# Graph attention kernel, layer 3: the slope of heads 1 and 3 moved from ScalarE to GpSimd

## The diff under test

In layer 3 the tiles of heads 1 and 3 no longer have a `prelu` on ScalarE. GpSimd takes max(4 x row, source) in one instruction, the row having been scaled by ALPHA/4 when ScalarE copied it, and adds the mask in a second one (`bend`), into one of three buffers. VectorE's `mask` then reads the row and this tile. The rows of heads 1 and 3 of graph 1 are now copied to SBUF, that of head 2 is not. GpSimd's adjacency sum and first residual sums wait until VectorE has made graph 0's four blocks of bias. All of `STARTS` and `ENGINES` is new (left out below): order and choice of engine change in every stage.

```diff
@@ -74,11 +74,12 @@
     "split_rest": {VECTOR: 0.36}, "split_lo": {VECTOR: 0.36}, "rel_masks": {VECTOR: 0.6}, "relout_out": {VECTOR: 0.45},
     "masks": {VECTOR: 1.4}, "h3_out": {VECTOR: 0.52},
     "pv2": {VECTOR: 1.14}, "pv3_out": {VECTOR: 1.41}, "block_norm": {VECTOR: 0.27},
-    "rstd": {GPSIMD: 0.75}, "block_rstd": {GPSIMD: 0.65}, "residual0": {GPSIMD: 2.6},
+    "bend": {GPSIMD: 2.1}, "rstd": {GPSIMD: 0.75}, "block_rstd": {GPSIMD: 0.65}, "residual0": {GPSIMD: 2.6},
     "residual1": {GPSIMD: 0.7}, "residual2": {GPSIMD: 0.7}}
 HOP = 0.2
 WARMING = 7
 HELD = 3
+BENT, BENT_DEEP = (1, 3), 3
 PARTS = 3 * HALVES
 WARM_GAP, WARM_SHARE, WARM_COST = 0.8, 0.5, 0.215
 
@@ -101,19 +102,19 @@
         rstd = add("block_rstd", b, (n, c), before, ("block_rstd", b, (n, c - 1)) if c else None)
         return add("block_norm", b, (n, c), rstd, ("block_norm", b, (n, c - 1)) if c else None)
 
-    last_score, last_mask, masked0 = None, None, []
+    last_score, last_mask, masked0, bent = None, None, [], []
     for b in range(BATCH):
         def of_last(stage, n):
             return (stage, b - 1, n) if b else None
 
 
-        add("residual0", b, 0)
+        add("residual0", b, 0, ("allow", 0, C - 1))
         if b == 0:
             biased = []
             for c in range(C):
                 biased.append(add("allow", b, c, biased[-1] if c else None))
         else:
-            biased = [add("bias0", b, 0, add("adj_sum", b, 0))] * C
+            biased = [add("bias0", b, 0, add("adj_sum", b, 0, ("allow", 0, C - 1)))] * C
         if b == 0:
             for g in range(GROUPS):
                 for side in range(2):
@@ -218,8 +219,14 @@
             for h in range(H3):
                 tile = (3, b, h, c)
                 held_back = ("mask", 1, (2, 1, 0, C - 1)) if b == 0 and c >= HELD else None
-                mask = add("mask", b, tile, target_rows[h], mask, held_back)
-                leaky = add("prelu", b, tile, mask, *scores)
+                if h in BENT:
+                    free = bent[-BENT_DEEP] if len(bent) >= BENT_DEEP else None
+                    leaky = add("bend", b, tile, target_rows[h], free, held_back, ("masks", b, 0), *scores)
+                    leaky = mask = add("mask", b, tile, target_rows[h], mask, held_back, leaky)
+                    bent.append(mask)
+                else:
+                    mask = add("mask", b, tile, target_rows[h], mask, held_back)
+                    leaky = add("prelu", b, tile, mask, *scores)
                 four.append(add("evac", b, tile, add("turn", b, tile, add("exp", b, tile, leaky))))
             summed = add("sum3", b, c, *four, *scores)
             rows = add("pv3T", b, c, add("pv3", b, c, summed))
@@ -281,7 +288,7 @@
 
 def copied(b, n):
 
-    return b == 0 or n == H3
+    return b == 0 or n - 1 in BENT
 
 
 def gat_opens(stage, b, n):
...
@@ -444,6 +451,8 @@
 TILES = [tile for _engine, stage, _b, tile in SCHEDULE if stage == "mask"]
 NUMBER = {tile: t for t, tile in enumerate(TILES)}
 
+GAT_TILES = [tile for tile in TILES if tile[0]]
+BENT_TILES = [NUMBER[tile] for tile in GAT_TILES if tile[0] == 3 and tile[2] in BENT]
 ON_DVE = {(stage, NUMBER.get(n, (b, n))) for engine, stage, b, n in SCHEDULE if engine == VECTOR}
 
 WORK, GAT = USES
...
         bias2, bias3 = bias0, adj_s
         V = each("V", [P, C * H0, 2 * DH])
+        bent = sb("bent", [P, BENT_DEEP, N])
         masked, probs = sb("masked", [P, DEEP, N + 4]), sb("probs", [P, DEEP, N])
         probsT = sb("probsT", [P, TURNED_DEEP, C, P])
...
         masked_done, sloped, exp_done, turned = sem("masked_done"), sem("sloped"), sem("exp_done"), sem("turned")
         evac_act, evac_dve = sem("evac_act"), sem("evac_dve")
+        bend_made = sem("bend_made")
         acc_done, acc_out = sem("acc_done"), sem("acc_out")
         ln_var, ln_rstd, ln_out = by_half("ln_var"), by_half("ln_rstd"), by_half("ln_out")
...
@@ -717,6 +728,7 @@
             load_adj(adj_s[1][:], adj[1], adj_loaded)
             load_adj(adjT_s[1][:], adjT[1], adjT_loaded)
             pool.wait_ge(pool_const, 3 + 2 * BATCH)
+            pool.wait_ge(bias0_ready, C)
 
             def adj_sum_step(b, _n):
 
@@ -769,6 +781,21 @@
                 pool.wait_ge(*ln_rows(b, 2, chunks_of(half).stop - 1))
                 add_row(b, half, y0, w["relb"])
 
+            def bend_step(b, t):
+
+                _layer, _b, h, c = TILES[t]
+                k = BENT_TILES.index(t)
+                to = bent[:, k % BENT_DEEP, :]
+                pool.wait_ge(st3_ready[b], HALVES)
+                pool.wait_ge(*gat_taken(b, f"targets{h + 1}"))
+                pool.wait_ge(masks_ready[b], 2)
+                if k >= BENT_DEEP:
+                    pool.wait_ge(masked_done, BENT_TILES[k - BENT_DEEP] + 1)
+                nc.gpsimd.tensor_scalar(to, targets[b][:, h, :], 4.0, st3[b][:, c, h:h + 1], ALU.mult, ALU.max)\
+                    .then_inc(bend_made, 1)
+                pool.wait_ge(bend_made, 2 * k + 1)
+                nc.gpsimd.tensor_tensor(to, to, bias3[b][:, c, :], ALU.add).then_inc(bend_made, 1)
+
             def augment_step(_b, _n):
 
                 pool.wait_ge(prep_ready, 1)
@@ -776,7 +803,7 @@
                 nc.gpsimd.tensor_copy(w["w2x"], wa_s[:, 0:2]).then_inc(augmented, 1)
                 nc.gpsimd.tensor_copy(w["w3x"], wa_s[:, 2:2 + 2 * H3]).then_inc(augmented, 1)
 
-            steps = {"adj_sum": adj_sum_step, "augment": augment_step, "residual0": residual0_step, "residual1": residual1_step, "residual2": residual2_step,
+            steps = {"bend": bend_step, "adj_sum": adj_sum_step, "augment": augment_step, "residual0": residual0_step, "residual1": residual1_step, "residual2": residual2_step,
                      "rstd": rstd_step, "block_rstd": block_rstd_step}
             for stage, b, n in steps_of(GPSIMD):
                 steps[stage](b, n)
@@ -1124,7 +1151,10 @@
                     nc.scalar.activation(probs[:, t % DEEP, :], masked[:, t % DEEP, 0:N], ACT.Exp, bias=negmax[:, t:t + 1],
                                          scale=-1.0).then_inc(exp_done, 1)
                 else:
-                    act.wait_ge(sloped, t - TILES0 + 1)
+                    if t in BENT_TILES:
+                        act.wait_ge(masked_done, t + 1)
+                    else:
+                        act.wait_ge(sloped, sum(TILES0 <= k <= t and k not in BENT_TILES for k in range(len(TILES))))
                     col = den_column(tile)
                     nc.scalar.activation(probs[:, t % DEEP, :], masked[:, t % DEEP, 0:N], ACT.Exp,
                                          bias=masked[:, t % DEEP, N:N + 1], scale=-1.0, accum_out=den[tile[1]][:, col:col + 1]).then_inc(exp_done, 1)
@@ -1190,7 +1220,9 @@
 
                 if b:
                     act.wait_ge(*made(b, f"rel{R - 1}"))
-                gat_copy(b, f"targets{n}", targets[b][:, n - 1, :])
+                ps, read = gat_take(b, f"targets{n}")
+                nc.scalar.activation(targets[b][:, n - 1, :], ps[:], ACT.Copy, scale=ALPHA / 4 if n - 1 in BENT else 1.0)\
+                    .then_inc(read, 1)
 
             def wh_out_step(b, half):
                 ps, read = gat_take(b, f"wh{half}")
@@ -1310,11 +1342,11 @@
                 if layer == 0:
                     dve.wait_ge(scores_done, t + 1)
                     dve.wait_ge(bias0_ready, C + 1 if b else c + 1)
-                    src, bias, scale, least = score_bank(t)[:], bias0[b], -SCALE, negmax[:, t:t + 1]
+                    src, bias, scale, least = score_bank(t)[:], bias0[b][:, c, :], -SCALE, negmax[:, t:t + 1]
                 elif layer == 2:
                     dve.wait_ge(masks_ready[b], 1)
                     dve.wait_ge(targets_done, b + 1)
-                    src, bias, scale = row_bank[:], bias2[b], -1.0
+                    src, bias, scale = row_bank[:], bias2[b][:, c, :], -1.0
                 else:
                     dve.wait_ge(masks_ready[b], 2)
                     if copied(b, h + 1):
@@ -1323,10 +1355,14 @@
                     else:
                         dve.wait_ge(rows3_done[h], 1)
                         src = rows3[h][:]
-                    bias, scale = bias3[b], -1.0
+                    bias, scale = bias3[b][:, c, :], -1.0
+                    if t in BENT_TILES:
+                        k = BENT_TILES.index(t)
+                        dve.wait_ge(bend_made, 2 * k + 2)
+                        bias, scale = bent[:, k % BENT_DEEP, :], -4.0
                 if t >= DEEP:
                     dve.wait_ge(exp_done, t - DEEP + 1)
-                nc.vector.tensor_tensor_reduce(out=masked[:, t % DEEP, 0:N], in0=src, in1=bias[:, c, :], scale=scale,
+                nc.vector.tensor_tensor_reduce(out=masked[:, t % DEEP, 0:N], in0=src, in1=bias, scale=scale,
                                                scalar=BIG, op0=ALU.add, op1=ALU.min, accum_out=least)\
                     .then_inc(masked_done, 1)
 
```

(18 more changed lines are left out.)

## What the kernel has to compute

```python
def _L3_gnn_ref(node_feats, adj_matrix, W, b, a):
    ...
    h = (node_feats @ W.T + b).reshape(Bb, Nn, Hh, Cc)
    a_src, a_dst = (a[:, :Cc], a[:, Cc:])
    l_src = jnp.einsum('bihc,hc->bih', h, a_src)
    l_dst = jnp.einsum('bjhc,hc->bjh', h, a_dst)
    logits = jax.nn.leaky_relu(l_src[:, :, None, :] + l_dst[:, None, :, :], ALPHA)
    logits = jnp.where(adj_matrix[..., None] == 1, logits, NEG_INF)
    probs = jax.nn.softmax(logits, axis=2)
    out = jnp.einsum('bijh,bjhc->bihc', probs, h)
    return out.reshape(Bb, Nn, Hh * Cc)
```

## Baseline

| | before |
|---|---|
| median of 3 runs | 209.49 us (208.52 to 226.19) |
| the profiled execution's own time | 209.29 us |
| span of its slowest core | 207.5 us (cores 204.4 to 207.5) |
| granted TensorE clock, by core | 0.962 to 0.983 |
| busy: PE, DVE, ACT, POOL | 180.8, 175.4, 155.8, 51.3 us |
| chain that ended last | PE 34%, DVE 27%, ACT 17%, issue 14% |
| busy tenths of DVE, 40 slices | 0597999889899999996566999999799799799963 |
| busy tenths of ACT | 2177996599988998949315982399999989999930 |
| busy tenths of POOL | 7900199200102032240021344300200540000121 |

### Its profile

One profiled execution on the slowest core, in us unless ns is written; L12 is line 12 of the kernel. 1 busy time (PEld: TensorE's weight loads), 2 busy tenths in 40 slices (PEclk: granted clock), 3 DMA queues, 4 the chain that ended last, 5 costly groups with the idle time before them and its releaser, 6 DMA issues.

```text
span 207.5 us, 5243 instructions; the slowest of 8 cores (204.4 to 207.5 us)
## 1 busy us (share of the span) xinstructions
PE 180.8 (87%) x1780; PEld 133.4 (64%) x1793; DVE 175.4 (85%) x533; ACT 155.8 (75%) x325; POOL 51.3 (25%) x79
## 2 busy tenths in 40 slices
PE   7969999699999999999999997999898986867650
PEld 2337566378788878846788794656776755645540
DVE  0597999889899999996566999999799799799963
ACT  2177996599988998949315982399999989999930
POOL 7900199200102032240021344300200540000121
PEclk9999999699999999999999999999999999699885
DMA  5999802898000000000000000000000001000002
GB/s 117 189 158 191 243 14 98 118 220 246 5 5 0 3 2 0 6 3 0 0 3 0 0 0 5 0 0 3 2 3 2 3 0 38 0 3 3 3 0 63
DMA packets 7002, 9.07 MB, mean 44 GB/s; under 512 B 704, under 2 KB 5952, under 8 KB 6976
## 3 DMA queue, kind: packets, MB, share of 16 engines
q1 hardware_dynamic: 4352, 5.71, 10.8%
q0 software_dynamic: 2336, 2.63, 8.3%
q10 hardware_dynamic: 288, 0.39, 0.9%
HBM read 9.52 MB, written 1.31 MB: 52 GB/s over the span
## 4 chain that ended last, share of the span: by engine, by line
PE 34%; DVE 27%; ACT 17%; issue 14%; DMA 3%; POOL 2%; DVEq 1%; ACTq 0%; POOLq 0%
PE tr_ps L855 12%; DVE masked L1329 7%; ACT probs L1129 6%; ACT masked L1186 5%; PE work_ps L991 4%; PE acc_ps L868 4%; DMA adjT_s<-adjT_in 3%; PE work_ps L971 3%; PE scores_ps L900 3%; ACT probsT L1134 2%; ACT probs L1124 2%; DVE stats L1363 2%; PE scores_ps L908 1%; DVE probsT L1335 1%; PE scores_ps L868 1%
## 5 line engine op out<-in xcount | busy, mean ns | idle before, releaser
L855 PE MATMUL tr_ps<-ident,probs 128*128 128x128 f32 x416 | 63.6, 285 | 10.5 <-ACT probs L1129 7.2
L855 PEld LDWEIGHTS tr_ps<-ident,probs 128*128 128x128 f32 x416 | 48.6, 145 | 29.3 <-ACT probs L1129 13.1
L1124 ACT ACTIVATE probs<-masked,negmax 128x512 f32<-128x512 f32 x64 | 44.1, 722 | 5.8 <-DVE negmax L1329 5.4
L1134 ACT ACTIVATE probsT<-tr_ps 128x512 f32<-128x512 f32 x64 | 37.2, 593 | 8.4 <-PE tr_ps L855 8.3
L753 POOL TENSOR_TENSOR rstd<-mv,half_neg 128x2 f32<-128x2 f32 x16 | 13.2, 824 | 84.3 <-DVE mv L1366 84.3
L1329 DVE CUSTOM_DVE_ANT_0 masked<-scores_ps,bias 128x512 f32<-128x512 f32 x46 | 30.3, 685 | 4.1 <-PE scores_ps L908 1.5
L1129 ACT ACTIVATE probs<-masked 128x512 f32<-128x512 f32 x40 | 28.7, 717 | 1.9
L1335 DVE COPY probsT<-tr_ps 128x512 f32<-128x512 f32 x40 | 27.2, 686 | 3.4 <-PE tr_ps L855 3.2
L991 PE MATMUL work_ps<-wide,y_parts 128*128 128x512 bf16 x92 | 23.1, 379 | 0.7 <-DVE y_parts L1454 0.5
L1186 ACT ACTIVATE masked<-masked,st 128x513 f32<-128x513 f32 x32 | 22.1, 713 | 0.7 <-DVE masked L1329 0.7
L760 POOL TENSOR_TENSOR rstd<-mv,half_neg 128x1 f32<-128x1 f32 x16 | 9.9, 621 | 46.3 <-DVE mv L1374 46.3
(11 more groups left out here) (219 smaller groups left out, 334.6 us busy)
## 6 DMA issues: line engine op xcount, KB each, us to landing
stack<-parts_d SPq DMA_DIRECT2D x8, 192.0 KB, 6.7
rest_s<-rest_w_in SPq DMA_DIRECT2D x1, 901.0 KB, 9.7
parts_d<-scratch SPq DMA_DIRECT2D x6, 128.0 KB, 2.7
more_s<-more_w_in SPq DMA_DIRECT2D x1, 578.0 KB, 9.1
adj_s<-adj_in POOLq DMA_DIRECT2D x1, 512.0 KB, 10.1
adjT_s<-adjT_in POOLq DMA_DIRECT2D x1, 512.0 KB, 15.2
x_s<-x_in SPq DMA_DIRECT2D x2, 256.0 KB, 9.8
stack<-parts_d SPq DMA_DIRECT2D x4, 128.0 KB, 6.9
```

What stands on the lines that cost most here:

```text
L855: ins = nc.tensor.transpose(tr[t % 2][:, c * P:(c + 1) * P], probs[:, t % DEEP, c * P:(c + 1) * P], ident[:])
L1124: nc.scalar.activation(probs[:, t % DEEP, :], masked[:, t % DEEP, 0:N], ACT.Exp, bias=negmax[:, t:t + 1], scale=-1.0).then_inc(exp_done, 1)
L1134: nc.scalar.activation(probsT[:, t % TURNED_DEEP], chunks(tr[t % 2]), ACT.Copy).then_inc(evac_act, 1)
```

## Expected

No single bound, ScalarE clearest in layer 3. Terms: -2.3 last stage, -2 graph 0's slopes, +4 and +2 stretching, -1 early adds, +1 GpSimd's waits on VectorE: +1.7 us, so 211.2 us, range 206.8 to 215.2.

## Measured

The edit cost 5.3% of the run time.

| | before | changed |
|---|---|---|
| median | 209.51 us | 220.18 us (219.31 to 221.78) |
| ratio | 1 | 1.053, 95% interval 1.045 to 1.062 |
| the profiled execution's slowest core, span | 207.5 us | 217.5 us |
| busy PE, DVE, ACT, POOL | 180.8, 175.4, 155.8, 51.3 us | 184.2, 176.4, 152.3, 101.5 us |
| first row of graph 0's layer 3 copied, at | 133.20 us | 129.04 us |

The account below looks back on a forecast made before the run.

Parts of the forecast that it names:

- the estimate of the first GpSimd instruction: Layer 3, heads 1 and 3: a GpSimd step reading one tensor takes two thirds of a 1.27 us add, 0.8 us.
- 2.1 us per tile, eight 17 us: it fits, narrowly: Last stage: GpSimd's two steps take 2.1 us per tile, 17 us for eight, within a stage of 24 us.
- the sum: Whole kernel: all gains and losses added, +1.7 us, which gave the forecast of 211.2 us.
- The gain in the last stage: Graph 1's layer 3: eight slopes leave ScalarE, about 5.3 us; after added work and sharing with VectorE, 2.3 us gained.
- the early adds: GpSimd's early additions wait, so VectorE's additions beside them stretch less: about 1 us gained.
- The middle stage was forecast to gain 2 us: Graph 0's layer 3: the slopes taken from ScalarE gain 2 us.
- masks waiting for GpSimd: Last stage: tiles of heads 1 and 3 come at GpSimd's pace, put at 2.1 us per tile.
- VectorE's stretched instructions: Layer 3: VectorE's masks reading two SBUF tensors stretch beside GpSimd, costing 4 us in the last stage, 2 in graph 0.

## Afterwards

### Why the prediction was wrong: GpSimd's first step takes 1.99 us, not 0.8

The kernel was forecast at 211.2 us (206.8 to 215.2), no clear change; it took 220.18, slower by 5.3%.

**The main cause** is GpSimd's time per tile: 3.33 us, 26.6 us for the eight tiles of the last stage, where before the change all 16 tiles passed in 24.0 us. It was shown by dose. With GpSimd's two steps replaced by six fills that read nothing and take 3.39 us per tile, the kernel took 221.84 us (ratio 1.058, the change 1.053); with five fills, 2.80 us per tile, 212.22 us; with only the 1.16 us add left, 207.23 us, 0.8% faster than before. The same by stage, each the median of the eight cores of the profiled run (us). The middle stage runs from the first copied row of graph 0's layer 3 to the copy of the first half of graph 1's turned layer 3 input, the last stage from there to the end:

| kernel | layer 3 begins at | middle stage | last stage |
|---|---|---|---|
| before | 131.5 | 35.8 | 37.6 |
| changed | 129.1 | 44.7 | 43.6 |
| six fills for the two steps | 130.2 | 44.0 | 43.6 |
| five fills | 128.7 | 41.1 | 39.4 |
| only the add left | 128.7 | 38.2 | 37.2 |
| both steps kept, masks not waiting for them | 129.4 | 46.4 | 43.9 |
| both steps adds | 130.0 | 42.7 | 38.1 |
| slopes back on ScalarE, new order kept | 128.6 | 38.6 | 43.8 |

**The step that failed** is the estimate of the first GpSimd instruction, the product with 4 and the maximum with one number per partition. It was set at two thirds of an add of 1.27 us (1.28 in the row), 0.8 us, because it reads one tensor where the add reads two. It took 1.99 us, longer than the add. With it fell "2.1 us per tile, eight 17 us: it fits, narrowly". No row of the kernel before had this form on GpSimd, and the estimate carried the whole sign of the result; the sum should have been worked out at 2 us too. The Trainium skill, "GPSIMD Engine Reference", section "3.1 Elementwise — side-by-side cycle accounting", gives 769 ns as the best case for 512 elements and 2.6 cycles an element as the floor of two inputs. At the 1.2 GHz used there the second is an estimated 1.11 us, near the 1.03 to 1.16 us of the adds here; the first was no guide to this step, and the measured 1.99 us decides.

**The gain in the last stage was smaller than forecast.** The forecast took ScalarE for the bound there and put the gain at 2.3 us. With GpSimd's part cheap (the add alone) the stage took 37.2 us instead of 37.6 by the median core (on the profiled slowest cores 36.9 and 38.4; before, only two of the eight cores took over 37.7). ScalarE was hardly relieved: on those slowest cores it had 9 slopes there instead of 17, but 9 evacuations instead of 4, 19 exponentials instead of 17 and a second row copy, 27.28 us of work against 27.95. With the slopes back and the same evacuations it had 34.37 us and the stage took 44.2 us on that core.

**The new order had a price without a term.** Layer 3 of graph 0 began 2.3 us earlier by the median core, where 1 us was forecast for the early adds. VectorE's 128-column addition fell from 0.47 to 0.23 us; how much of the 2.3 us is this and how much the new order wasn't tried. But in the two runs of the new order without the 1.99 us step (the add alone, and the slopes back) the middle stage took 38.2 and 38.6 us, not 35.8: 2.4 to 2.7 us that the forecast put at nothing. The middle stage was forecast to gain 2 us and lost 8.8; the other 6 us or so are GpSimd's, six tiles in a row at 3.33 us (the first ones more). The order was also laid out for a GpSimd tile of 2.1 us, the cost in the table from which the starts are planned; whether an order laid out for 3.3 us loses less wasn't tried. And TensorE's granted clock in that stage fell from 1.00 to 0.92 on the profiled core. With six fills the one core at 1.00 took 42.64 us for it, six at 0.96 took 43.8 to 44.1 and one at 0.92 took 45.15 us; in the changed kernel cores at 0.92 took 43.3 to 44.9 and cores at 0.96 took 44.5 to 44.8 us. So the lower clock can be 1 to 2.5 us of the 8.8 us, but a core at full clock was still 6.8 us over the 35.8.

**The queue was missing.** The forecast looked only at masks waiting for GpSimd. With that wait taken away the kernel was no faster (222.33 us), since GpSimd's reciprocal deviations stood in its queue behind the steps; VectorE waited 7.3 us for one of them. Both ways the kernel waits for GpSimd's total.

**Contention was seen and mis-sized in its effect.** The forecast gave 6 us to VectorE's stretched instructions. The masks did stretch, from 0.69 to 0.88 us (graph 0) and 0.99 us (graph 1) on average for heads 1 and 3, about 4 us in all, but on an engine that was waiting: without GpSimd's reads and at the same pace the time was the same. With a first step made an add, so that the tile came nearer the forecast 2.1 us (2.2 to 3.0 us), single masks took up to 1.64 us, VectorE was busy 185.6 us instead of 176.4, and the kernel took 215.25 us, 5.3 us over before. So with a quicker first step the stretching matters; how much of the 5.3 us is its part, and how much the new order's, wasn't separated. The Trainium skill, "SBUF — State Buffer", section "Who interferes with whom", says that a VectorE instruction with two SBUF inputs contends with a GpSimd instruction that reads SBUF, not with one that only writes. The trace agrees: 1.09 us beside the reading step, 0.69 us beside fills.

**Undoing GpSimd's steps alone doesn't give the old time back.** With the slopes of heads 1 and 3 back on ScalarE in the new order the kernel took 214.12 us, as evacuations had moved there too and ScalarE was busy 9.62 us of every 10 from 175 to 195 us.

### What to carry to other kernels

Before moving work to an idle engine, find a row with the same instruction form on that engine; where there is none, price it at twice the guess and see whether the sign changes. Add up the engine's whole queue over the stage, since in-order work that others need (here the norms' deviations) waits behind the new steps even where the direct wait is removed. When an experiment swaps a cost for a stand-in, match its duration first: five fills instead of six would have pointed to the wrong cause. And compare stages by the median core, not only by the slowest: of the 4.2 us by which layer 3 began earlier, 1.8 were one late core's.

### What the runs showed of the hardware

- GpSimd, 512 columns of float: a scalar instruction with product and maximum 1.99 us, an add of two tensors 1.16 us and of a tensor to itself 1.03 us, a fill 0.54 us, all undisturbed. Why the scalar form is the slow one (two operations, the maximum, the number per partition) wasn't tried.
- A VectorE mask of two SBUF tensors takes 0.69 us alone, 1.09 us beside a long GpSimd step and up to 1.64 us beside back-to-back adds; with one input in PSUM it stays at 0.68 us. GpSimd's scalar step is stretched too, from 1.99 us to 2.38 and 2.83 us in the change beside VectorE's instructions over 2,048 columns and its masks, and up to 2.84 us where VectorE ran its masks without waiting.
